# Layer norms with epsilon inside the statistics, fewer filler matmuls, and halves taken apart

## The chip, the cores and the metric

One Trainium2 chip, all 8 cores, one launch. Each core works on one of eight images (16 x 16 tokens of 96 channels) with the same program; nothing is exchanged between cores. The metric is the device time in microseconds of the slowest core. The engines of a core are called PE (TensorE, matmuls and transposes), DVE (VectorE), ACT (ScalarE), POOL (GpSimd) and SP (which issues the DMAs here).

## The reference

Four layers, one after the other, on tokens x of 96 channels:

```
# layer 0: norm, 2D FFT, complex block product, ReLU, inverse FFT, norm, MLP
xs = irfft2(relu(blockproduct(rfft2(ln(x)), w1) + b1));  x = xs + x + mlp(ln(xs))
# layer 1: norm, projection, 3x3 depthwise convolution, mixing by four scans, norm, projection, norm, MLP
m = mix(conv(ln(x) @ w_in + b_in));  x = x + ln(m) @ w_out + b_out;  x = x + mlp(ln(x))
# layer 2: causal attention, then two products with sign weights, each quantised by a group's largest value
t = t + attn(ln(t));  t = t + q(gelu(q(ln(t) @ sign1 + b1)) @ sign2 + b2)
# layer 3: causal attention, then a mixture of four experts, of which two are taken
t = t + attn(ln(t)) + b_proj;  t = t + moe(ln(t))
# ln(x) = (x - mean) / sqrt(var + 1e-5), over the channels
```

## The kernel before

A core holds its 256 tokens as two halves of 128 partitions. Nine layer norms run through it in the order L0A, L0B, L1A, L1M, L1B, A2, F2, A3, MO. Each engine has its own program, written out by hand in order; engines wait for each other on semaphores, and DVE and POOL also wait on their own where an instruction reads what the one before wrote.

A norm is a hand-over between four engines. For each half, DVE's `norm` makes statistics (L811, `bn_stats`, six numbers a token: count, mean and squared deviations of the even and of the odd channels), aggregates them to mean and variance (L814, `bn_aggr`), and adds epsilon to the variance (L817). POOL's `rstd_of` (L1101) raises it to the power -1/2. DVE subtracts and multiplies (L824, `normed`; `mixed` in L1M). PE's `turn` (L335) transposes the normed half; ACT copies the transposed first half to SBUF, DVE the second (`turned_half`). Then PE goes on with products on both (`by_halves`): for each part of the weights in `first` both halves, then the rest. For norms in `APART` DVE runs statistics, aggregate and epsilon of one half and then of the other; for the others it does both statistics, then both aggregates, then both epsilons. `meanwhile` is the copy or sum that updates the residual X, both halves at once, ahead of the first normed half (in L0B ahead of the second).

While PE waits for a norm it issues filler matmuls, `keep_warm(n, bank)` (L324): products of zeros, 512 columns each, into a PSUM bank that nobody reads. They stand in PE's order ahead of the wait: 4 in L0B, 8 in L1A, L1B and MO, 7 in L1M, 5 in A2 and A3, 2 in F2; `turn` also issues one between the two transposes, except in L0B and L1B, where the residual product (`add_residual`, L363) stands there. Two fillers stand ahead of `spread` (L594), by which PE brings the first quantiser's largest value to all partitions, and six behind it.

The second quantiser ends layer 2: DVE finds the largest output (L1026), PE spreads it, DVE derives the bounds, clips both halves in one instruction (L1029, `qy2`), and adds them scaled to X, half by half (L1037). Norm A3 follows at once, on the same engine.

Of the kernel before, what the change touches and what calls it, by code (L numbers as in the profile page):

```python
# [23 lines left out]
P = 128  # L24
# [36 lines left out]
START_WAIT, NORM_WAIT, IDFT_WAIT, ATTN_WAIT = 9, 8, 4, 5  # L61
# [15 lines left out]
NORMS = 9  # L77

# [29 lines left out]
def build_program(nc):  # L108
# [9 lines left out]
    with ctx:  # L118
# [47 lines left out]
        stats, moments = sb("stats", [P, NORMS, HALVES, 6]), sb("moments", [P, NORMS, HALVES, 2])  # L166
# [49 lines left out]
        stats_ready, moments_ready, eps_added = sem("stats_ready"), sem("moments_ready"), sem("eps_added")  # L216
# [57 lines left out]
        APART = (L0B, L1A, L1B, A2)  # L274
# [43 lines left out]
        def _(pe):  # L318
# [10 lines left out]
            def turn(l, opened=None):  # L329

                if l != F2:
                    keep_warm(*((IDFT_WAIT, 0) if l == L0B else (ATTN_WAIT, idle_bank[l]) if l in (A2, A3) else (NORM_WAIT, 4)))
                for t in range(HALVES):
                    pe.wait_ge(normed_ready, HALVES * l + t + 1)
                    nc.tensor.transpose(psum[0:C, turn_banks[l][t], 0:P], normed[:, t, :], ident).then_inc(turn_filled, 1)  # L335
                    if t == 0:
                        if opened is None:
                            keep_warm(1, idle_bank[l])
                        else:
                            add_residual(*opened, start=True)  # L340
# [104 lines left out]
            keep_warm(3, idle_bank[L1A])  # L445
# [20 lines left out]
            keep_warm(NORM_WAIT - 1, 4)  # L466
# [136 lines left out]
            keep_warm(2, 4)  # L603
# [11 lines left out]
            keep_warm(2, 4)  # L615
# [187 lines left out]
        def _(dve):  # L803
            def norm(l, src, dst, ready=None, meanwhile=None):


                for halves in ((0,), (1,)) if l in APART else (range(HALVES),):
                    for t in halves:
                        if ready:
                            ready(t)  # L810
                        nc.vector.bn_stats(stats[:, l, t, :], src(t)).then_inc(stats_ready, 1)  # L811
# [3 lines left out]
                    for t in halves:  # L815
                        dve.wait_ge(moments_ready, HALVES * l + t + 1)
                        nc.vector.tensor_scalar(moments[:, l, t, 1:2], moments[:, l, t, 1:2], LN_EPS, None, ALU.add  # L817
                                                ).then_inc(eps_added, 1)
                for t in range(HALVES):

                    if meanwhile and t == int(l == L0B):
                        meanwhile()
# [23 lines left out]
            def norm_update(l, bank, filled, count, bias=None):  # L846

                def to_sbuf():
                    for t in range(HALVES):
# [13 lines left out]

            dve.wait_ge(x_loaded, 16)
# [15 lines left out]
            def add_to_input():  # L880

                dve.wait_ge(bias_added, 1)
                for t in range(HALVES):
# [141 lines left out]
            outputs = psum[:, QDOWN_BANK:QDOWN_BANK + HALVES, 0:C]  # L1025
# [248 lines left out]
```

## Time and profile before

| | us |
|---|---|
| runs of the kernel before | 114.6 and 116.26, median 115.43 |
| profiled execution, slowest core | 113.71 |
| its span from first to last instruction | 111.9 |
| spans of all eight cores | 108.8 to 111.9 |
| PE busy in the span | 101.7 (91%) |
| of that, the 85 fillers | 25.2 |
| DVE, ACT and POOL busy | 63.9, 38.1, 28.5 |

All times are of the slowest core, core 1, if no other is named. A timeline row gives start and length in us, engine, line, operation, what it writes and reads, its size and count; behind it, in brackets, for how long the engine stood idle and which instruction ended that. Where a row has a count over one, its length goes from the first start to the last end. PE's ends are modelled and matmuls overlap, so on PE starts are to be read rather than ends.

### The profile page before, as it was taken

The page shows a single profiled execution, that of the slowest core. Times are in us where ns is not written, and L with a number is a line of the kernel's source. Part 1 is how long each engine was busy: PE and PEld are TensorE (multiplying, and loading weights), DVE is VectorE, ACT ScalarE, POOL GpSimd, SP SyncE. Part 2 cuts the span into 40 slices and gives each one's busy share as a digit, 9 for nine tenths or more (in the row PEclk, how much of TensorE's full clock was granted, in tenths as well). Part 3 has the DMA queues.
Part 4 walks back from the last instruction along what each step waited for, and adds up shares of the span by engine and source line. Part 5 has one row for each costly group of instructions (what it writes and reads, how often), then busy time and mean ns, then how long its engine had stood idle before and what let it go on. Part 6 is the DMA issues. An engine that isn't in the chain of part 4 may idle for free.

```text
span 111.9 us, 1781 instructions; the slowest of 8 cores (108.8 to 111.9 us)
## 1 busy us (share of the span) xinstructions
PE 101.7 (91%) x653; PEld 67.4 (60%) x653; DVE 63.9 (57%) x212; ACT 38.1 (34%) x113; POOL 28.5 (25%) x48
## 2 busy tenths in 40 slices
PE   6739999999998999999997899989999699999990
PEld 3237434447873995687664475745375447698990
DVE  2505999115886645765478736575749854464241
ACT  5002011030321102149259760045036955083700
POOL 2300799692126006303000203000320110360000
PEclk9999999999999999999999999999999999999999
DMA  1999999997000000000000000000000000000001
GB/s 40 194 224 241 289 408 237 351 333 284 5 0 0 3 6 0 0 0 0 0 0 3 0 6 0 0 0 0 0 3 6 0 0 0 0 6 0 0 0 35
DMA packets 1658, 7.48 MB, mean 67 GB/s; under 512 B 465, under 2 KB 593, under 8 KB 1522
## 3 DMA queue, kind: packets, MB, share of 16 engines
q1 hardware_dynamic: 1650, 7.37, 23.0%
q8 instruction: 5, 0.08, 0.3%
q14 instruction: 3, 0.02, 0.1%
HBM read 7.27 MB, written 0.10 MB: 66 GB/s over the span
## 4 chain that ended last, share of the span: by engine, by line
PE 73%; ACT 9%; DVE 6%; DMA 6%; issue 2%; POOL 0%; SPq 0%; DVEq 0%; ACTq 0%
PE psum L324 12%; ACT probs L766 8%; DMA pack_fft_sb<-pack_fft 6%; PE psum L658 5%; PE psum L450 4%; PE psum L404 4%; PE psum L649 4%; PE psum L410 3%; PE psum L335 3%; PE psum L369 3%; PE psum L394 3%; PE psum L540 3%; PE psum L506 3%; PE psum L377 3%; PE psum L582 2%; PE psum L363 2%
## 5 line engine op out<-in xcount | busy, mean ns | idle before, releaser
L324 PE MATMUL psum<-warm 128*64 128x512 bf16 x85 | 25.2, 421 | 0.9 <-POOL warm L1112 0.9
L1101 POOL TENSOR_TENSOR rstd<-moments,exponent 128x1 f32<-128x1 f32 x18 | 9.8, 551 | 42.6 <-DVE moments L817 42.6
L324 PEld LDWEIGHTS psum<-warm 128*64 128x64 bf16 x85 | 8.7, 116 | 10.7 <-issue 4.0
L766 ACT ACTIVATE probs<-psum,nmax 128x128 f32<-128x128 f32 (+1 forms) x24 | 9.7, 453 | 2.6 <-DVE nmax L960 2.6
L289 POOL TENSOR_TENSOR by_im<-spec_w_sb,spectrum 96x576 f32<-96x576 f32 (+1 forms) x3 | 7.6, 2551 | 7.1 <-DMA spec_w_sb<-spec_w 7.1
L532 PE MATMUL psum<-pack_fft_sb,probs 128*128 128x128 f32 x36 | 6.6, 291 | 2.6 <-ACT probs L766 2.6
L289 DVE TENSOR_TENSOR by_re<-spec_w_sb,spectrum 96x1152 f32<-96x1152 f32 (+1 forms) x4 | 8.8, 2258 | 0.0
L811 DVE BATCH_NORM_STATS2 stats<-psum 128x6 f32<-128x96 f32 (+1 forms) x14 | 3.8, 278 | 6.8 <-PE psum L437 2.1
L532 PEld LDWEIGHTS psum<-pack_fft_sb,probs 128*128 128x128 f32 x36 | 3.7, 140 | 5.8 <-ACT probs L766 4.9
L960 DVE TENSOR_REDUCE nmax<-psum 128x1 f32<-128x128 f32 (+1 forms) x24 | 6.5, 346 | 1.2 <-PE psum L522 1.2
L704 ACT ACT_TABLE_LOAD x5 | 6.4, 1283 | 0.8 <-PEq L1269 0.7
L796 ACT ACTIVATE hidden<-psum,pack_l_sb 128x256 f32<-128x256 f32 x12 | 5.2, 469 | 3.5 <-PE psum L649 2.0
L658 PE MATMUL psum<-pack_l_sb,hidden 128*128 128x96 f32 x48 | 6.0, 275 | 0.0
L658 PEld LDWEIGHTS psum<-pack_l_sb,hidden 128*128 128x128 f32 x48 | 5.8, 192 | 0.2
L1159 POOL COPY rec_wide<-rec 128x256 f32<-128x256 f32 (+1 forms) x4 | 1.4, 345 | 17.5 <-DVE rec L973 17.5
L766 ACT ACTIVATION_READ_ACCUMULATOR probs<-psum,nmax 128x1 f32 x24 | 5.7, 240 | 0.0
L967 DVE COPY probs_t<-psum 128x384 f32<-128x384 f32 x10 | 5.1, 540 | 0.9 <-PE psum L532 0.9
L725 ACT ACTIVATE sums<-psum 128x288 f32<-128x288 f32 x3 | 1.2, 411 | 12.2 <-PE psum L410 12.2
L1085 DVE SCALAR_TENSOR_TENSOR X<-psum,gates,X 128x96 f32<-128x96 f32 x8 | 2.4, 316 | 5.1 <-PE psum L658 5.0
L824 DVE TENSOR_SCALAR normed<-psum,moments,rstd 128x96 f32<-128x96 f32 x12 | 4.5, 373 | 0.9 <-POOL rstd L1101 0.4
L404 PE MATMUL psum<-by_im,pack_fft_sb 96*32 96x144 f32 x48 | 4.7, 448 | 0.0
L700 ACT ACTIVATE normed_t<-psum 96x128 f32<-96x128 f32 x4 | 1.1, 273 | 10.3 <-PE psum L335 10.3
(167 smaller groups left out, 182.9 us busy)
## 6 DMA issues: line engine op xcount, KB each, us to landing
pack_l_sb<-pack_l SPq DMA_DIRECT2D x1, 1802.0 KB, 22.3
spec_w_sb<-spec_w SPq DMA_DIRECT2D x3, 432.0 KB, 9.2
pack_l_sb<-pack_l SPq DMA_DIRECT2D x1, 914.5 KB, 17.4
pack_l_sb<-pack_l SPq DMA_DIRECT2D x1, 898.5 KB, 12.1
pack_l_sb<-pack_l SPq DMA_DIRECT2D x1, 885.5 KB, 14.7
taps_sb<-taps SPq DMA_DIRECT2D x1, 648.0 KB
pack_fft_sb<-pack_fft SPq DMA_DIRECT2D x1, 449.0 KB, 6.2
spec_b_sb<-spec_b SPq DMA_DIRECT2D x1, 108.0 KB, 6.3
```

What stands on the lines that cost most here:

```text
L289: engine.tensor_tensor((by_im if ri else by_re)[:, rows, :], spec_w[:, rows, :], spectrum[:, ri, :].unsqueeze(1).broadcast_to([C, n, POS]) ...
L324: mm(psum[0:WARM, bank, :], warm[:, :], warm[:, :].unsqueeze(1).broadcast_to([P, 512 // WARM, WARM]), start=True, stop=True)
L404: mm(psum[strip(j), SPEC_BANK + i, POS * r:POS * r + POS], block if r else minus_block, by_im[:, 2 * (CHUNK_O * i + j) + 1 - r, :], start= ...
L532: ins = nc.tensor.transpose(psum[:, PROBS_TURN[h], half(n)], probs[:, h, half(n)], ident)
L658: ins = mm(psum[:, edown_bank(e, t), 0:C], hidden[:, e, k, half(t)], e_w2[:, e, k, :], start=(k == 0), stop=(k == HT - 1))
L704: nc.scalar.activation(idle[:, 1:2], idle[:, 0:1], f)
L766: ins = nc.scalar.activation(probs[:, h, cols], psum[:, SCORE_BANKS[h], cols], ACT.Exp, bias=nmax[:, t, h:h + 1], accum_out=prob_sums[:, t ...
L796: nc.scalar.activation(hidden[:, e, k, :], psum[:, n % EUP_BANKS, 0:TOK], ACT.Gelu, bias=e_b1[:, e, k:k + 1]).then_inc(ehidden_ready, 1)
L824: nc.vector.tensor_scalar(dst(t), src(t), moments[:, l, t, 0:1], rstd[:, l, t:t + 1], ALU.subtract, ALU.mult).then_inc(normed_ready, 1)
L960: ins = nc.vector.tensor_reduce(nmax[:, t, h:h + 1], psum[:, SCORE_BANKS[h], cols], AX.X, ALU.max, negate=True)
L967: nc.vector.tensor_copy(probs_t[:, h, :], psum[:, PROBS_TURN[h], 0:BLOCKS]).then_inc(probs_dve, 1)
L1101: nc.gpsimd.tensor_tensor(rstd[:, l, t:t + 1], moments[:, l, t, 1:2], exponent[:, t:t + 1], ALU.pow).then_inc(rstd_ready, 1)
```

## The change

- The statistics get a third tuple per half (count 0, mean 0, squared deviations epsilon times the number of channels). POOL writes it once at the start with three memsets, DVE waits for them ahead of norm L0A. The aggregate then reads nine numbers and its variance contains epsilon; the epsilon instruction is gone and POOL waits for the aggregate.
- Fillers ahead of a turn: L0B 4 to 3, L1A, L1B and MO 8 to 5, L1M 7 to 6, A2 5 to 3, A3 5 to 4, F2 2 to none. The filler between the two transposes is gone everywhere. Behind the turn of L1A there are 5 instead of 3, ahead of the first `spread` 1 instead of 2.
- F2, A3 and MO join the norms that take halves apart. In F2 and MO each half's X update stands ahead of its own normed half. In A3 the clip and the X update of the second quantiser are done half by half inside the norm.

```diff
-START_WAIT, NORM_WAIT, IDFT_WAIT, ATTN_WAIT = 9, 8, 4, 5
+START_WAIT = 9
+NORM_WAIT = {L0B: 3, L1A: 5, L1M: 6, L1B: 5, A2: 3, F2: 0, A3: 4, MO: 5}
...
-        stats, moments = sb("stats", [P, NORMS, HALVES, 6]), sb("moments", [P, NORMS, HALVES, 2])
+        stats, moments = sb("stats", [P, NORMS, HALVES, 9]), sb("moments", [P, NORMS, HALVES, 2])
...
-        APART = (L0B, L1A, L1B, A2)
+        APART = (L0B, L1A, L1B, A2, F2, A3, MO)
+        EARLY = (F2, MO)
...
             def turn(l, opened=None):
-                if l != F2:
-                    keep_warm(*((IDFT_WAIT, 0) if l == L0B else (ATTN_WAIT, idle_bank[l]) if l in (A2, A3) else (NORM_WAIT, 4)))
+                keep_warm(NORM_WAIT[l], 0 if l == L0B else idle_bank.get(l, 4))
                 for t in range(HALVES):
                     pe.wait_ge(normed_ready, HALVES * l + t + 1)
                     nc.tensor.transpose(psum[0:C, turn_banks[l][t], 0:P], normed[:, t, :], ident).then_inc(turn_filled, 1)
-                    if t == 0:
-                        if opened is None:
-                            keep_warm(1, idle_bank[l])
-                        else:
-                            add_residual(*opened, start=True)
+                    if t == 0 and opened is not None:
+                        add_residual(*opened, start=True)
...
             turn(L1A)
-            keep_warm(3, idle_bank[L1A])
+            keep_warm(5, idle_bank[L1A])
...
-            keep_warm(NORM_WAIT - 1, 4)
+            keep_warm(NORM_WAIT[L1M], 4)
...
-            keep_warm(2, 4)
             turn(F2)
...
-            keep_warm(2, 4)
+            keep_warm(1, 4)
             spread(0, 0)
...
-                        nc.vector.bn_stats(stats[:, l, t, :], src(t)).then_inc(stats_ready, 1)
+                        nc.vector.bn_stats(stats[:, l, t, 0:6], src(t)).then_inc(stats_ready, 1)
                     for t in halves:
                         dve.wait_ge(stats_ready, HALVES * l + t + 1)
                         nc.vector.bn_aggr(moments[:, l, t, :], stats[:, l, t, :]).then_inc(moments_ready, 1)
-                    for t in halves:
-                        dve.wait_ge(moments_ready, HALVES * l + t + 1)
-                        nc.vector.tensor_scalar(moments[:, l, t, 1:2], moments[:, l, t, 1:2], LN_EPS, None, ALU.add
-                                                ).then_inc(eps_added, 1)
                 for t in range(HALVES):
-                    if meanwhile and t == int(l == L0B):
-                        meanwhile()
+                    if meanwhile and l in EARLY:
+                        meanwhile((t,))
+                    elif meanwhile and t == int(l == L0B):
+                        meanwhile(range(HALVES))
...
+            dve.wait_ge(eps_tuples, 3)
             dve.wait_ge(x_loaded, 16)
             norm(L0A, x_half, to_normed)
...
-            def clip_down(_):
-                nc.vector.tensor_scalar(qy2[:, :, :], outputs, qtop[:, 1:2], qlow[:, 1:2], ALU.min, ALU.max
+            def clip_down(t):
+                nc.vector.tensor_scalar(qy2[:, t, :], outputs[:, t, :], qtop[:, 1:2], qlow[:, 1:2], ALU.min, ALU.max
                                         ).then_inc(qy2_ready, 1)
             quantiser(1, QSPREAD_BANK, clip_down, (part("l2", "top"), part("l2", "low")))
-            dve.wait_ge(qy2_ready, 1)
             dve.wait_ge(qscaled, 2)
-            for t in range(HALVES):
+            def add_output(t):
+                if t:
+                    clip_down(t)
+                dve.wait_ge(qy2_ready, t + 1)
                 nc.vector.scalar_tensor_tensor(X[:, t, :], qy2[:, t, :], qscale[:, 1:2], X[:, t, :], ALU.mult, ALU.add
                                                ).then_inc(x_updated, 1)
-            norm(A3, x_half, to_normed, lambda t: dve.wait_ge(x_updated, HALVES * (UP_F2 - 1) + t + 1))
+                dve.wait_ge(x_updated, HALVES * (UP_F2 - 1) + t + 1)
+            norm(A3, x_half, to_normed, add_output)
...
                 for t in range(HALVES):
-                    pool.wait_ge(eps_added, HALVES * l + t + 1)
+                    pool.wait_ge(moments_ready, HALVES * l + t + 1)
                     nc.gpsimd.tensor_tensor(rstd[:, l, t:t + 1], moments[:, l, t, 1:2], exponent[:, t:t + 1], ALU.pow
...
             nc.gpsimd.memset(exponent[:, :], -0.5).then_inc(exponent_ready, 1)
+            nc.gpsimd.memset(stats[:, :, :, 6:8], 0.0).then_inc(eps_tuples, 1)
+            nc.gpsimd.memset(stats[:, :, :, 8:9], LN_EPS * C).then_inc(eps_tuples, 1)
+            pool.wait_ge(eps_tuples, 2)
+            nc.gpsimd.memset(stats[:, L1M, :, 8:9], LN_EPS * INNER).then_inc(eps_tuples, 1)
```

## Rows read from the trace of the kernel before

**Rows 1.** The page's chain of waits, shares of the span by line.
```profile
PE psum L324 12%; ACT probs L766 8%; DMA pack_fft_sb<-pack_fft 6%; PE psum L658 5%; PE psum L450 4%; PE psum L404 4%; PE psum L649 4%; PE psum L410 3%; PE psum L335 3%; PE psum L369 3%; PE psum L394 3%; PE psum L540 3%; PE psum L506 3%; PE psum L377 3%; PE psum L582 2%; PE psum L363 2%
```

**Rows 2.** All cores: spans; timeline: start, length, the convolution L450, core 0 then 1.
```profile
core 0: 108.8 us, clock 1.000
core 1: 111.9 us, clock 0.999
...
33.09 4.14 PE L450 MATMUL psum<-tap_w,pieces 97*128 97x192 f32 x24 [0.34 <-DVE pieces L903]
...
36.14 4.14 PE L450 MATMUL psum<-tap_w,pieces 97*128 97x192 f32 x24 [0.34 <-DVE pieces L903]
```

**Rows 3.** Timeline of core 1, turn of L1A: start us, length us, engine, line.
```profile
32.32 0.18 DVE L814 BATCH_NORM_AGGREGATE moments<-stats 128x2 f32<-128x6 f32 x1
32.54 0.15 DVE L817 TENSOR_SCALAR moments<-moments 128x1 f32<-128x1 f32 x1
32.61 0.25 DVE L811 BATCH_NORM_STATS2 stats<-psum 128x6 f32<-128x96 f32 x1
...
32.77 1.12 POOL L1101 TENSOR_TENSOR rstd<-moments,exponent 128x1 f32<-128x1 f32 x2 [4.38 <-DVE moments L817]
...
33.93 0.38 DVE L824 TENSOR_SCALAR normed<-psum,moments,rstd 128x96 f32<-128x96 f32 x1
...
32.30 1.91 PE L324 MATMUL psum<-warm 128*64 128x512 bf16 x8
34.72 0.31 PE L335 MATMUL psum<-pack_fft_sb,normed 128*96 128x128 f32 x1
```

**Rows 4.** Timeline, turn of L0B: first normed half, first transpose.
```profile
27.68 0.37 DVE L824 TENSOR_SCALAR normed<-psum,moments,rstd 128x96 f32<-128x96 f32 x1
...
28.11 0.31 PE L335 MATMUL psum<-pack_fft_sb,normed 128*96 128x128 f32 x1
```

**Rows 5.** Timeline, turn of L1M: weight load of the first transposes, and its wait.
```profile
43.54 0.17 PEld L470 LDWEIGHTS psum<-pack_fft_sb,mixed 128*96 128x96 f32 x2 [0.41 <-DVE mixed L824]
```

**Rows 6.** Timeline, turn of L1B: first aggregate, first transpose.
```profile
45.90 0.18 DVE L814 BATCH_NORM_AGGREGATE moments<-stats 128x2 f32<-128x6 f32 x1
...
47.78 0.31 PE L335 MATMUL psum<-pack_fft_sb,normed 128*96 128x128 f32 x1
```

**Rows 7.** Timeline, turn of A2: first aggregate, second transpose.
```profile
51.70 0.18 DVE L814 BATCH_NORM_AGGREGATE moments<-stats 128x2 f32<-128x6 f32 x1
...
54.17 0.31 PE L335 MATMUL psum<-pack_fft_sb,normed 128*96 128x128 f32 x1
```

**Rows 8.** Timeline, turn of F2: both statistics, second transpose.
```profile
67.08 0.49 DVE L811 BATCH_NORM_STATS2 stats<-psum 128x6 f32<-128x96 f32 x2 [1.02 <-PE psum L582]
...
69.83 0.32 PE L335 MATMUL psum<-pack_fft_sb,normed 128*96 128x128 f32 x1
```

**Rows 9.** Timeline, first quantiser: its maximum, and PE spreading it.
```profile
72.18 0.16 DVE L1015 TENSOR_REDUCE qmax<-qpart 128x1 f32<-128x3 f32 x1
...
72.58 0.32 PE L594 MATMUL psum<-pack_fft_sb,qmax 128*128 128x128 f32 x1
```

**Rows 10.** Timeline, second quantiser and A3: clip, X updates, second transpose.
```profile
77.95 0.48 DVE L1029 TENSOR_SCALAR qy<-psum,qtop,qlow 128x192 f32<-128x192 f32 x1
78.46 0.55 DVE L1037 SCALAR_TENSOR_TENSOR X<-qy,qscale,X 128x96 f32<-128x96 f32 x2
...
81.23 0.32 PE L335 MATMUL psum<-pack_fft_sb,normed 128*96 128x128 f32 x1
```

**Rows 11.** Timeline, turn of MO: both statistics, second transpose.
```profile
94.15 0.49 DVE L811 BATCH_NORM_STATS2 stats<-psum 128x6 f32<-128x96 f32 x2 [1.02 <-PE psum L582]
...
96.69 0.31 PE L335 MATMUL psum<-pack_fft_sb,normed 128*96 128x128 f32 x1
```

**Rows 12.** Stretches: busy us (instructions) by engine, PEclk, DMA; core 3, then 0.
```profile
7.00:11.00 4.00, 3.01 (x10) 2.54 (x11) 1.30 (x2) 0.82 (x3) 0.00 (x0) 0.60 1.05 248
...
56.00:60.00 4.00, 2.71 (x16) 1.52 (x17) 3.43 (x11) 4.00 (x21) 0.40 (x1) 1.00 0.01 2
```

More of the change, by code:

```diff
@@ L214, in build_program @@
         sign_centred, sign_ready, sign_zero = sem("sign_centred"), sem("sign_ready"), sem("sign_zero")
[L216 removed]
+        stats_ready, moments_ready, eps_tuples = sem("stats_ready"), sem("moments_ready"), sem("eps_tuples")
         rstd_ready, normed_ready = sem("rstd_ready"), sem("normed_ready")
@@ L846, in norm_update, with to_sbuf @@
             def norm_update(l, bank, filled, count, bias=None):
-                def to_sbuf():
-                    for t in range(HALVES):
+                def to_sbuf(halves):
+                    for t in halves:
                         new = psum[:, bank + t, 0:C]
@@ L878, in _, with add_to_input @@
             nc.vector.tensor_scalar(dst, src, 0.0, None, ALU.max).then_inc(filtered_dve, 1)
-            def add_to_input():
+            def add_to_input(halves):
                 dve.wait_ge(bias_added, 1)
-                for t in range(HALVES):
+                for t in halves:
                     nc.vector.tensor_tensor(X[:, t, :], psum[:, IDFT_BANK + t, 0:C], X[:, t, :], ALU.add).then_inc(x_updated, 1)
@@ L1025, in _ @@
             outputs = psum[:, QDOWN_BANK:QDOWN_BANK + HALVES, 0:C]
+            def clip_down(t):
+                nc.vector.tensor_scalar(qy2[:, t, :], outputs[:, t, :], qtop[:, 1:2], qlow[:, 1:2], ALU.min, ALU.max
+                                        ).then_inc(qy2_ready, 1)
             nc.vector.tensor_reduce(qmax[:, 1:2], outputs, AX.XY, ALU.max, apply_absolute_value=True).then_inc(qmax_step, 1)
-            def clip_down(_):
-                nc.vector.tensor_scalar(qy2[:, :, :], outputs, qtop[:, 1:2], qlow[:, 1:2], ALU.min, ALU.max
-                                        ).then_inc(qy2_ready, 1)
             quantiser(1, QSPREAD_BANK, clip_down, (part("l2", "top"), part("l2", "low")))
-            dve.wait_ge(qy2_ready, 1)
             dve.wait_ge(qscaled, 2)
-            for t in range(HALVES):
+            def add_output(t):
+                if t:
+                    clip_down(t)
+                dve.wait_ge(qy2_ready, t + 1)
                 nc.vector.scalar_tensor_tensor(X[:, t, :], qy2[:, t, :], qscale[:, 1:2], X[:, t, :], ALU.mult, ALU.add
                                                ).then_inc(x_updated, 1)
-            norm(A3, x_half, to_normed, lambda t: dve.wait_ge(x_updated, HALVES * (UP_F2 - 1) + t + 1))
+                dve.wait_ge(x_updated, HALVES * (UP_F2 - 1) + t + 1)
+            norm(A3, x_half, to_normed, add_output)
             attention_dve(1, A3)
```

## Prediction

> **What bounds the kernel now.** I read the shares of the chain of waits first [rows 1]: the costliest single piece of the chain is L324, the filler matmuls, with 12% of the 111.9 us span. Work that computes nothing stands on the path, so it matters where a filler ends later than the data it covers for. Second, all cores [rows 2]: spans run from 108.8 us (core 0) to 111.9 us (core 1), but from the first convolution to the end core 0 takes 108.8 - 33.09 = 75.7 us and core 1 111.9 - 36.14 = 75.8. So cores differ only in the load stage ahead of it, and what is saved behind it is saved on every core. Third, the timeline around each normalisation, where the reader should follow one pattern [rows 3]: DVE makes statistics, aggregate and epsilon; POOL raises to -1/2 (two halves 1.12); DVE writes normed; PE, which has been issuing fillers, transposes each half, with one filler between the halves.
>
> **Unit prices, all from [rows 3, 4].** The first aggregate ends at 32.50, epsilon starts at 32.54, ends at 32.69, POOL starts at 32.77. Without epsilon POOL starts 0.08 after the aggregate, at 32.58: **0.19 earlier**. Eight fillers take 1.91, so each is worth at most 0.24; as they overlap in the pipeline I take **0.22** (an estimate). POOL's second power ends at 33.89, normed starts 0.04 later; normed ends at 28.05 and PE starts 0.06 later [rows 4]. A DVE instruction that depends on the one ahead starts 0.04 after its end (32.50 to 32.54), one that doesn't can start 0.07 after the other's start (32.54 to 32.61); for aggregates I take 0.10 (an estimate between 0.07 and the full 0.18).
>
> **The change, turn by turn.** Each term is the PE start that releases the next products, before minus after.
>
> L1A: powers 32.58 to 33.70, second normed 33.74 to 34.12, second transpose 34.18. Before it stood at 34.72 [rows 3], although its normed half ended at 34.31: a filler between the halves held it. Five fillers end three times 0.22 earlier and no longer decide. 0.54; behind it five fillers stand where three did, 5 x 0.22 behind a transpose at 34.18, which just meets the convolution's new start (36.14 - 0.54 = 35.60), so I take **0.52**.
>
> L0B: PE waited for normed (28.05, then 28.11), and normed for DVE, which was still at the second half's epsilon [rows 4]. That slot goes: **0.19**. The fillers go from 4 to 3 and stay ahead of it.
>
> L1M (its halves stay together): PE's start at 43.54 is again one on normed [rows 5], fillers and normed ending within 0.02 of each other; one filler fewer is 0.22 and the epsilon 0.19 to 0.22: **0.20**.
>
> L1B, the pattern of L1A with the residual product between the halves: aggregate ends 46.08, power 46.16 to 46.72, normed from about 46.80 (behind the two X updates on DVE) to 47.17, transpose 47.23 instead of 47.78 [rows 6]: **0.55**. Five fillers would end 0.66 earlier than eight, so they don't hold it.
>
> A2: second transpose at the aggregate's start plus L1A's 1.86, 51.70 + 1.86 = 53.56, before 54.17 [rows 7]: 0.61. The first is held by its three fillers and comes only two fillers, 0.43, earlier. The products need both: **0.52**.
>
> F2 now takes its halves apart and has no fillers: first statistics 67.08 to 67.35, aggregate to 67.56, powers 67.64 to 68.76, second normed 68.80 to 69.17, transpose 69.23; before 69.83 [rows 8]. **0.60**. Each half's X update now stands just ahead of its own normed, in time in which DVE would wait for POOL, so it is free; without that cover it would be 0.2 each.
>
> First quantiser: qmax ends at 72.34, plus 0.06 is 72.40; PE's L594 came at 72.58, behind two fillers [rows 9]. With one: **0.18**.
>
> MO as F2: 94.15 + (69.23 - 67.08) = 96.30, before 96.69 [rows 11]: **0.39**.
>
> A3 is the one turn where the edit adds to the path. Before, one 192-wide clip (0.48) from 77.95, both X updates (0.55), statistics, aggregates, epsilons and powers led to the second transpose at 81.23 [rows 10]. After, per half: clip 0.37 (as a 96-wide pass, rows 4), X 0.31 ((0.55 + 0.08)/2, two that overlap by 0.08), statistics 0.25 to 0.27 [rows 3, 8], each 0.04 behind the one before. First aggregate at 79.01; second clip 0.10 later; X, statistics and aggregate end at about 80.34; one power (0.55, half of rows 3's pair) from 80.42; normed 81.01 to 81.35 (0.34: from SBUF a little under rows 4); transpose 81.40. The second half is **0.15 to 0.20 later**: the first half's early power gains nothing, because the product waits for both. I take -0.17. That there is no filler between the halves and four ahead instead of five changes nothing here.
> The Trainium skill, VectorE: DVE Perf Modes (Rules for kernel authors), says that a chained VectorE op pays its drain whatever the semaphores, and to minimise the count of ops. By that the dropped epsilon is right and the second clip wrong; A3's second clip would start at the aggregate's end, and the loss would be 0.25. The row against a full drain is the 0.07 from epsilon to the next statistics [rows 3].
>
> The **third tuple** makes every aggregate read 9 numbers instead of 6, which no row shows. Low bound: nothing; a gain is excluded, since the instruction reads more. High bound: in proportion, half of 0.18, 0.09. Epsilon on one number took 0.15, the aggregate on six 0.18 [rows 3], so three more are worth 0.015; I take that, nine times on the path: **-0.14** (0 to -0.8). The new memsets on POOL and DVE's wait for them lie in the first microseconds, beside the 6% of the span in which the chain waits for the pack_fft load [rows 1]: nothing; L0A's own epsilon is worth nothing for the same reason. Uncovered, three memsets would be about 0.3.
>
> Sum: 0.52 + 0.19 + 0.20 + 0.55 + 0.52 + 0.60 + 0.18 + 0.39 - 0.17 - 0.14 = 2.84, say **2.8 us**. The profiled execution, 113.71 us (111.9 of span and 1.8 around it), becomes 110.9. It was below both runs shown (114.6 and 116.26, median 115.43), whose difference I put on the load stage [rows 2], so the same 2.8 is taken from the median: **112.6 us**, 2.4% less.
>
> **Rivals.** (a) *The aggregate is dear*: at 0.09 each the gain is 2.84 - 0.67 = 2.2 us, 113.3 us, under the bound of 2% (2.3 us, about what a measurement of this kernel tells from no change). For it: a tuple may cost a fixed share; against it: 0.15 for one number shows that most of 0.18 is not per number.
> (b) *Something else is late next*: the consumers of a turn need ACT's half, DVE's half and, at L1A, five fillers. If a third of the four large gains (L1A, L1B, A2, F2, 2.2 together) stays behind such a wait: gain 2.1, 113.3 us. For it: at A2 the fillers, at L1A the five behind the turn are within 0.15 of such a wait by my own sums; against it: both halves of a turn come earlier by about the same, and what follows them moves along.
> (c) *Slower, the clock*. Place: the turns of A2 and F2, next to the attention stages in which PE already idles. Core 3's granted clock was 0.60 of full speed in a stretch in which PE was busy for 3.01 of 4 us [rows 12]: the lower level, 1.2 GHz. If a later stage falls so for its length, PE-bound work such as the 4.14 us convolution [rows 2] doubles. It decides from 2.8 us of doubled work on; two stages of that size give 115.4 - 2.8 + 8.3 = 120.9 us. Against it: in an attention stage core 0 kept 1.00 with PE busy only 2.71 of 4 us [rows 12], and the new gaps at a turn are under 0.5 us.
> The Trainium skill, TensorE: Matmul & The Clock Gate (Part 1), states that the throttled clock is the default and that activity releases it, so fewer fillers would speak for (c). The row of core 3 agrees, that of core 0 bears more idleness at full clock; so the chance stays small.
> (d) *The fillers did not bind*: PE's records are modelled, and a transpose that seems to start behind a filler may have waited for normed in truth. Then only the epsilon's 0.19 is gained, at eight turns: 1.5, 113.9 us. For it: L0B and L1M already wait for normed [rows 4, 5]; against it: 0.41 from normed's end to the transpose at L1A, where L0B has 0.06.
>
> **How the numbers follow.** Forecast (gain 2.3 to 3.4): 0.68. (a) and (b) together 0.18, (d) 0.08, (c) 0.06, a third of it within 2%. The range goes from the forecast on the shortest execution seen, 113.71 - 2.8 = 110.9 (3.4 off the shorter run gives 111.2), over (a), (b) and (d), to (a) on the longer run, 116.26 - 2.2 = 114.1. Faster by over 2%: the forecast and a little of (a) and (b), 0.70; within 2%: 0.26; slower: 0.04.
>
> **What the new profile must show.** No L817-like instruction between aggregate and power, POOL 0.08 behind the aggregate; aggregates of 0.18 to 0.20 (0.27 would be (a)); PE's transposes at L1A, L1B, F2 and MO released by normed, not behind a filler; first to second transpose about 0.55 apart, which is one power; A3's second transpose 3.4 us behind its first clip, not 3.28; 1.00 as granted clock behind the load stage (else (c)); and from the first convolution to the end 75.8 - 2.2 = 73.6 us, since L0B and L1A lie ahead of it. The forecast is wrong if transposes still start right behind a filler, if an aggregate costs 0.25 or more, or if the ACT copies turn out to be what the products wait for.

## The result, and the profile after

| | before | after |
|---|---|---|
| median us of the runs, first chip (lowest to highest) | 116.22 (113.25 to 120.07, 10 runs) | 111.6 (109.58 to 113.17, 11 runs) |
| median us, a second chip | 115.74 (112.97 to 117.17, 11 runs) | 111.15 (109.72 to 113.38, 6 runs) |
| profiled execution, slowest core | 113.71 | 110.29 |
| its span | 111.9 (core 1) | 108.4 (core 6) |
| first transpose of L0B to the end | 83.76 | 80.67 |
| PE busy; of that the fillers | 101.7; 85 for 25.2 | 97.7; 65 for 19.8 |

The changed kernel is faster: 0.9648 of the time before, interval [0.9479, 0.9817], and 0.9761 [0.9677, 0.9844] on the second chip; ratios compare the executions in which no die ran at a lower clock than the other. Both intervals lie below 1 and reach over 0.98, so that it gains is shown, that it gains more than 2% is not. The predicted 112.6 us lay 1.0 above the median measured, inside the range, with a gain of 2.8 us where the profiled executions give 113.71 - 110.29 = 3.4.

The total of a single run scatters by two or three us, because cores leave the load stage at different times. That goes with TensorE's clock there: by the traces the slowest core of both profiles is the one whose granted clock rose for good last, core 1 at 23.0 us before and core 6 at 23.5 after, where core 0's rose at 16.7 and 16.2. The column PEclk of a stretch does not show this (for core 6 it reads 1.00 from 8 to 16 us), but the fillers do; core 0 after, then core 6:

```profile
16.34 0.40 PE L327 MATMUL psum<-warm 128*64 128x512 bf16 x1
16.51 0.64 PE L327 MATMUL psum<-warm 128*64 128x512 bf16 x1
```

A filler takes 0.40 us at the higher of the clock's two levels (2.4 GHz) and 0.64 at the lower (1.2 GHz); core 6's next one, at 24.31, took 0.40. PE was busy for all of 8 to 16 us on both cores, so what makes the rise early or late is not shown.

So I compare by stage: from one PE start to the next, and from L0B's first transpose to the end (the "stage" below). From the turn of L1A on, and wherever the granted clock is 1.00, steps agree within 0.04 us from core to core. The stage became 3.1 to 3.2 us shorter.

First the page's chain of waits, which answers [rows 1].

```profile
ACT probs L764 9%; PE psum L327 7%; DMA pack_fft_sb<-pack_fft 5%; PE psum L656 5%; PE psum L409 4%; PE psum L403 4%; PE psum L647 4%; PE psum L449 4%; PE psum L368 3%; PE psum L393 3%; POOL rstd L1103 3%; PE psum L539 3%; PE psum L505 3%; PE psum L337 3%; PE psum L376 2%
```

The filler line (now L327) falls from 12% to 7%, and POOL's power (L1103), which the list before did not show at all, stands on the chain with 3%. That is the change in one line: turns which waited for a filler now wait for the norm.

The timeline of core 6, turn by turn, answers [rows 2 to 9, 11]. Columns as in those: start, length, engine, line, operation; L809 makes the statistics, L812 is the aggregate, L1103 the power, L820 normed, L327 a filler, L337 the transpose, L593 `spread`. (The convolution's row, L449, is cut off where the view's window ends.)

```profile
27.36 0.33 DVE L820 TENSOR_SCALAR normed<-psum,moments,rstd 128x96 f32<-128x96 f32 x1
...
27.75 0.31 PE L337 MATMUL psum<-pack_fft_sb,normed 128*96 128x128 f32 x1
...
31.98 1.27 PE L327 MATMUL psum<-warm 128*64 128x512 bf16 x5
32.01 0.20 DVE L812 BATCH_NORM_AGGREGATE moments<-stats 128x2 f32<-128x9 f32 x1
32.12 0.23 DVE L809 BATCH_NORM_STATS2 stats<-psum 128x6 f32<-128x96 f32 x1
32.28 1.06 POOL L1103 TENSOR_TENSOR rstd<-moments,exponent 128x1 f32<-128x1 f32 x2 [4.21 <-DVE moments L812]
...
33.30 0.31 PE L337 MATMUL psum<-pack_fft_sb,normed 128*96 128x128 f32 x1
...
33.81 0.31 PE L337 MATMUL psum<-pack_fft_sb,normed 128*96 128x128 f32 x1 [0.20 <-DVE normed L820]
...
35.25 0.92 PE L449 MATMUL psum<-tap_w,pieces 97*128 97x192 f32 x4
...
42.50 0.17 PEld L469 LDWEIGHTS psum<-pack_fft_sb,mixed 128*96 128x96 f32 x2 [0.44 <-DVE mixed L820]
...
44.85 0.20 DVE L812 BATCH_NORM_AGGREGATE moments<-stats 128x2 f32<-128x9 f32 x1
...
46.16 0.31 PE L337 MATMUL psum<-pack_fft_sb,normed 128*96 128x128 f32 x1
...
50.09 0.20 DVE L812 BATCH_NORM_AGGREGATE moments<-stats 128x2 f32<-128x9 f32 x1
...
51.89 0.12 PEld L337 LDWEIGHTS psum<-pack_fft_sb,normed 128*96 128x96 f32 x1 [0.23 <-DVE normed L820]
...
64.95 0.27 DVE L809 BATCH_NORM_STATS2 stats<-psum 128x6 f32<-128x96 f32 x1 [1.02 <-PE psum L581]
...
67.06 0.31 PE L337 MATMUL psum<-pack_fft_sb,normed 128*96 128x128 f32 x1 [0.20 <-DVE normed L820]
...
69.41 0.16 DVE L1012 TENSOR_REDUCE qmax<-qpart 128x1 f32<-128x3 f32 x1
...
69.62 0.32 PE L593 MATMUL psum<-pack_fft_sb,qmax 128*128 128x128 f32 x1
...
91.43 0.27 DVE L809 BATCH_NORM_STATS2 stats<-psum 128x6 f32<-128x96 f32 x1 [1.02 <-PE psum L581]
...
93.54 0.31 PE L337 MATMUL psum<-pack_fft_sb,normed 128*96 128x128 f32 x1 [0.20 <-DVE normed L820]
```

Between aggregate and power there is no instruction left; POOL starts 0.07 behind the aggregate (32.21, 32.28). The second transposes of L1A, F2 and MO carry "0.20 <-DVE normed L820": PE waits for the norm, no longer for a filler. From the first aggregate to the second transpose L1A takes 33.81 - 32.01 = 1.80 us where it took 2.40 [rows 3]; from the first aggregate to the first transpose L1B takes 46.16 - 44.85 = 1.31 where it took 1.88 [rows 6]; from the first statistics to the second transpose F2 and MO both take 2.11 where they took 2.75 and 2.54 [rows 8, 11].

The aggregates as a group (row: line, count, shortest/median/longest in ns), and A3 on core 0, which answers [rows 10].

```profile
L812 DVE BATCH_NORM_AGGREGATE moments<-stats x18: 177/196/197, 3.4 to 92.1; 128x2 f32<-128x9 f32 x18
```

```profile
72.07 0.38 DVE L1025 TENSOR_SCALAR qy<-psum,qtop,qlow 128x96 f32<-128x96 f32 x1
72.56 0.32 DVE L1038 SCALAR_TENSOR_TENSOR X<-qy,qscale,X 128x96 f32<-128x96 f32 x1
...
73.21 0.20 DVE L812 BATCH_NORM_AGGREGATE moments<-stats 128x2 f32<-128x9 f32 x1
73.32 0.34 DVE L1025 TENSOR_SCALAR qy<-psum,qtop,qlow 128x96 f32<-128x96 f32 x1
...
74.79 0.31 PE L337 MATMUL psum<-pack_fft_sb,normed 128*96 128x128 f32 x1 [0.37 <-DVE normed L820]
...
75.58 0.31 PE L337 MATMUL psum<-pack_fft_sb,normed 128*96 128x128 f32 x1 [0.47 <-DVE normed L820]
```

Nine numbers cost 0.196 us where six cost 0.182. In A3 the second transpose comes 75.58 - 72.07 = 3.51 behind the first clip, where it was 3.28, and PE stands idle twice around the first transpose, 0.37 and 0.47 us. What followed on three of the eight cores shows in the stretches of core 0 and core 1 behind it (PE, PEld, DVE, ACT, POOL busy, then PEclk, the granted clock).

```profile
77.00:85.00 8.00, 7.88 (x49) 5.79 (x49) 5.35 (x18) 5.92 (x27) 0.40 (x1) 0.57 0.01 2
```

```profile
77.00:85.00 8.00, 6.77 (x55) 4.51 (x55) 5.66 (x20) 5.05 (x25) 0.98 (x2) 1.00 0.01 2
```

On core 0 the granted clock is 0.57 in the mean, most of the stretch at the lower of its two levels (1.2 GHz instead of 2.4), on core 1 it is 1.00. Core 0's scores and softmax there take 8.23 us instead of 7.50. Cores 4 (0.57) and 7 (0.67) show the same. It did not set this execution's time, since core 6, at 1.00 from 23.5 us to the end, was the slowest; core 7, with the fall, was 0.1 us shorter.

### The profile page after: what moved, and what is told of

It is laid out like the page before. It is cut to its first block, busy times and chain, and to the rows that moved or that the text cites. A ratio compares the mean times of both kernels' runs of the same rounds, so it can differ in the third digit from the quotient of the medians.

```text
span 108.4 us, 1728 instructions; the slowest of 8 cores (106.2 to 108.4 us)
## 1 busy us (share of the span) xinstructions
PE 97.7 (90%) x633; PEld 65.3 (60%) x633; DVE 62.5 (58%) x195; ACT 38.1 (35%) x113; POOL 28.9 (27%) x51
## 4 chain that ended last, share of the span: by engine, by line
PE 67%; ACT 10%; DVE 9%; DMA 5%; issue 3%; POOL 3%; SPq 0%; DVEq 0%; POOLq 0%; ACTq 0%
ACT probs L764 9%; PE psum L327 7%; DMA pack_fft_sb<-pack_fft 5%; PE psum L656 5%; PE psum L409 4%; PE psum L403 4%; PE psum L647 4%; PE psum L449 4%; PE psum L368 3%; PE psum L393 3%; POOL rstd L1103 3%; PE psum L539 3%; PE psum L505 3%; PE psum L337 3%; PE psum L376 2%
## 5 line engine op out<-in xcount | busy, mean ns | idle before, releaser
L1103 POOL TENSOR_TENSOR rstd<-moments,exponent 128x1 f32<-128x1 f32 x18 | 9.7, 550 | 41.4 <-DVE moments L812 41.4
L327 PE MATMUL psum<-warm 128*64 128x512 bf16 x65 | 19.8, 431 | 0.9 <-POOL warm L1114 0.9
L327 PEld LDWEIGHTS psum<-warm 128*64 128x64 bf16 x65 | 6.6, 118 | 8.5 <-issue 3.6
L809 DVE BATCH_NORM_STATS2 stats<-psum 128x6 f32<-128x96 f32 (+1 forms) x14 | 3.8, 272 | 6.9 <-PE psum L436 2.1
L337 PE MATMUL psum<-pack_fft_sb,normed 128*96 128x128 f32 x14 | 4.4, 311 | 1.9 <-DVE normed L820 1.7
L337 PEld LDWEIGHTS psum<-pack_fft_sb,normed 128*96 128x96 f32 x14 | 1.7, 124 | 6.0 <-DVE normed L820 5.9
L820 DVE TENSOR_SCALAR normed<-psum,moments,rstd 128x96 f32<-128x96 f32 x12 | 4.5, 373 | 0.8 <-POOL rstd L1103 0.3
## 6 DMA issues: line engine op xcount, KB each, us to landing
spec_b_sb<-spec_b SPq DMA_DIRECT2D x1, 108.0 KB, 6.0
```

What stands on the lines that cost most here:

```text
L327: mm(psum[0:WARM, bank, :], warm[:, :], warm[:, :].unsqueeze(1).broadcast_to([P, 512 // WARM, WARM]), start=True, stop=True)
L820: nc.vector.tensor_scalar(dst(t), src(t), moments[:, l, t, 0:1], rstd[:, l, t:t + 1], ALU.subtract, ALU.mult).then_inc(normed_ready, 1)
L1103: nc.gpsimd.tensor_tensor(rstd[:, l, t:t + 1], moments[:, l, t, 1:2], exponent[:, t:t + 1], ALU.pow).then_inc(rstd_ready, 1)
```

## Experiments

The theory: epsilon and fillers were one above the other on the same path, so that each part pays only with the other; A3 alone loses. The rivals: the fillers alone did it; the tuple alone did it; the end of the program, not the turns.

**e1, epsilon back.** The changed kernel with the epsilon instruction again.

```diff
-  nc.vector.bn_aggr(moments[:, l, t, :], stats[:, l, t, :]).then_inc(moments_ready, 1)
+  nc.vector.bn_aggr(moments[:, l, t, :], stats[:, l, t, 0:6]).then_inc(moments_ready, 1)
+  for t in halves:
+      dve.wait_ge(moments_ready, HALVES * l + t + 1)
+      nc.vector.tensor_scalar(moments[:, l, t, 1:2], moments[:, l, t, 1:2], LN_EPS, None, ALU.add).then_inc(eps_added, 1)
...
```

> The changed kernel with the epsilon instruction back between aggregate and power and the aggregate on six numbers again; fillers and halves as changed. From L0B's first transpose to the end the profile had 83.7 us before and 80.6 after. My theory (with fewer fillers the norm's own chain sets each turn): every turn behind L0B that is set by normed loses about 0.19 (L1A, L1M, L1B, F2, A3, MO; A2 half of it), 1.2 in all: 81.8. Rival (the fillers were the whole gain, DVE's extra instruction is covered): 80.6, as after. Aggregates 0.18 again, not 0.195.

Measured: 114.53 us (10 runs), ratio 1.0005 [0.9965, 1.0046]; stage 82.23, which is 1.6 more than after. The turn of L1A (core 6):

```profile
29.41 0.18 DVE L812 BATCH_NORM_AGGREGATE moments<-stats 128x2 f32<-128x6 f32 x1
29.62 0.15 DVE L815 TENSOR_SCALAR moments<-moments 128x1 f32<-128x1 f32 x1
29.86 1.13 POOL L1107 TENSOR_TENSOR rstd<-moments,exponent 128x1 f32<-128x1 f32 x2 [4.51 <-DVE moments L815]
...
30.20 0.15 DVE L815 TENSOR_SCALAR moments<-moments 128x1 f32<-128x1 f32 x1
```

POOL starts 0.45 behind the aggregate's start, where it was 0.27 in the fence above, and the pair of powers takes 1.13 instead of 1.06: the second epsilon ends at 30.35, POOL's second power can follow 0.07 to 0.09 behind that, and the first power ends at 30.41. So an epsilon costs about 0.18 + 0.07 = 0.25 at this turn, more than the 0.19 of the prediction. Steps: L1A 5.08 (after 4.84), L1M 3.42 (3.24), L1B 3.50 (3.20), A2's products 3.92 (3.75), F2 4.09 (3.92), A3 5.19 (4.79: there both epsilons lie in DVE's one chain), MO 4.05 (3.83). The ratio looks worse than the stage: on cores 1 and 4 of the profiled execution the clock fell at A3 and cost 2.1 us each (13.27 instead of 11.20 from A3's products to the projection), and others came late out of the load stage (the clock of the slowest, core 2, rose only at 32.2 us).

**e2, the tuple alone** (the kernel before with the third tuple and without the epsilon instruction) and **e3, the fillers alone** (the kernel before with the new counts).

```diff
e2:
-  nc.vector.tensor_scalar(moments[:, l, t, 1:2], moments[:, l, t, 1:2], LN_EPS, None, ALU.add).then_inc(eps_added, 1)
...
+  nc.gpsimd.memset(stats[:, :, :, 8:9], LN_EPS * C).then_inc(eps_tuples, 1)
...
e3:
-  START_WAIT, NORM_WAIT, IDFT_WAIT, ATTN_WAIT = 9, 8, 4, 5
+  NORM_WAIT = {L0B: 3, L1A: 5, L1M: 6, L1B: 5, A2: 3, F2: 0, A3: 4, MO: 5}
...
```

> The kernel before with the third tuple alone: no epsilon instruction, fillers and halves as before. My theory (the fillers end last at most turns): only A3 (0.19) gains behind L0B's transpose, and L0B itself up to 0.14 ahead of it; from L0B's first transpose to the end 83.5 us. Rival (each turn waits for normed, the fillers only seem to be in the way): 0.19 at every turn, 82.4.

> The kernel before with the new filler counts alone, epsilon instruction and halves as before. My theory: each turn then starts on normed as the old chain delivers it: L1A 0.33, L1M 0.02, L1B 0.27, A2 0.36, F2 0.38, the first quantiser 0.22, A3 0.06, MO 0.16: 1.8 together, 81.9 us from L0B's first transpose to the end; with the 0.2 of the tuple alone that is 2.0 of the 3.1, so a third of the gain comes only from both together. Rival (fillers are all): 80.6. Rival (fillers never bound): 83.7. Rival (the clock): a granted clock of 0.5 somewhere behind the load stage.

Measured, e2: 115.54 us (4 runs), stage 83.23. Of the 0.53 gained 0.33 lies behind the last X update; of the 0.20 ahead of it A3 has 0.17 (4.59 to 4.42), and L1A stayed at 5.42, L1B at 3.77, F2 at 4.49. (L0B, ahead of the stage, gained 0.14 on four cores: 2.91 instead of 3.05.) Its L1A shows why (core 1):

```profile
30.37 1.06 POOL L1098 TENSOR_TENSOR rstd<-moments,exponent 128x1 f32<-128x1 f32 x2 [4.34 <-DVE moments L814]
...
32.15 0.40 PE L324 MATMUL psum<-warm 128*64 128x512 bf16 x1
32.48 0.12 PEld L335 LDWEIGHTS psum<-pack_fft_sb,normed 128*96 128x96 f32 x1 [0.23 <-issue]
```

The powers end earlier, and the second transpose still stands behind a filler, waiting for nothing but issue. Measured, e3: 113.64 us, ratio 0.9868 [0.974, 0.9996], stage 82.04 to 82.11, a gain of 1.7: L1A 0.33, L1B 0.27, A2 0.36, F2 0.31, first quantiser 0.25, MO 0.10 net; next to nothing at L1M and A3. Its L1A, the weight loads of the two transposes (core 6):

```profile
33.14 0.12 PEld L335 LDWEIGHTS psum<-pack_fft_sb,normed 128*96 128x96 f32 x1 [0.86 <-DVE normed L820]
33.56 0.12 PEld L335 LDWEIGHTS psum<-pack_fft_sb,normed 128*96 128x96 f32 x1 [0.30 <-DVE normed L820]
```

Here both transposes wait for normed, which still has epsilon ahead of it. So 0.2 for the tuple alone and 1.7 for the fillers alone; with both, and A3 left together (e4 below), the turns up to the last X update give 81.47 - 78.21 = 3.3, of which F2 and MO apart are 0.2 (e6). The 1.2 us that are left belong to neither part: epsilon's steps were hidden under fillers, and once the fillers go they are what PE waits for. Both single-part rivals are out.

**e4, A3 together again**, all else as changed.

```diff
-        APART = (L0B, L1A, L1B, A2, F2, A3, MO)
+        APART = (L0B, L1A, L1B, A2, F2, MO)
...
+                nc.vector.tensor_scalar(qy2[:, :, :], outputs, qtop[:, 1:2], qlow[:, 1:2], ALU.min, ALU.max
```

> The changed kernel with one part undone: A3 takes its halves together again, with one clip and both X updates ahead of the statistics; tuple and fillers as changed. My theory (apart puts the second clip, update, statistics and aggregate behind the first half's on DVE): the stretch from the second quantiser's spread to A3's products, 4.59 us before and 4.79 after, becomes 4.35 to 4.4, and the whole 0.4 us faster than after. Rival (the loss at A3 is of the dearer aggregate, or of the missing filler between the transposes): 4.7 to 4.8, no change.

Measured: 112.15 us, ratio 0.9755 [0.9704, 0.9806]; A3's step 4.42 (after 4.79), its scores 1.72 (1.82), the stage 80.17. Together is 0.46 us better than apart, as core 1 shows:

```profile
73.41 0.48 DVE L1027 TENSOR_SCALAR qy<-psum,qtop,qlow 128x192 f32<-128x192 f32 x1
73.92 0.55 DVE L1035 SCALAR_TENSOR_TENSOR X<-qy,qscale,X 128x96 f32<-128x96 f32 x2
...
75.94 0.32 PE L337 MATMUL psum<-pack_fft_sb,normed 128*96 128x128 f32 x1 [0.18 <-DVE normed L820]
...
76.46 0.32 PE L337 MATMUL psum<-pack_fft_sb,normed 128*96 128x128 f32 x1 [0.20 <-DVE normed L820]
```

The second transpose comes 3.05 behind the clip instead of 3.51. PE's two idle pieces there are 0.18 and 0.20, and no core's clock fell at A3. The ratio itself can't tell this from the changed kernel; the stage does.

**e5, no filler behind the load stage.**

```diff
-NORM_WAIT = {L0B: 3, L1A: 5, L1M: 6, L1B: 5, A2: 3, F2: 0, A3: 4, MO: 5}
+NORM_WAIT = {L0B: 0, L1A: 0, L1M: 0, L1B: 0, A2: 0, F2: 0, A3: 0, MO: 0}
...
-            keep_warm(5, idle_bank[L1A])
...
-            keep_warm(6, 4)
```

> The changed kernel without any filler behind the load stage (turns, quantisers, behind L1A): PE stands idle for 1 to 2 us at every norm and quantiser. My theory (fillers bind in two places only, A2's first transpose by 0.1 and the convolution by 0.03, and the clock holds): from L0B's first transpose to the end 80.4 to 80.5 us instead of 80.6, granted clock 1.00 up to the end on every core once it has risen. Rival (the clock): with PE idle at each turn the granted clock falls to 0.5 somewhere behind the load stage, and PE-bound stretches there double: 84 us or more.

Measured: 122.36 us (before on that chip 116.64), stage 91.96, mean granted clock 0.77 to 0.84 over the eight cores. My theory, 80.4, missed by over 11 us; the rival held. Core 1, two of its stretches, the convolution and then A3 with most of its attention:

```profile
36.00:44.00 8.00, 7.44 (x25) 7.47 (x26) 2.76 (x9) 0.33 (x1) 0.21 (x1) 0.57 0.00 1
...
81.00:98.00 17.00, 14.42 (x73) 10.48 (x74) 10.65 (x37) 6.92 (x30) 2.38 (x5) 0.50 0.00 0
```

In the first the clock is mostly at the lower level, and the convolution's step takes 7.31 instead of 4.00; in the second it is there throughout. Its A3 showed PE idle for 2.24 us ahead of the first transpose. So the fillers that remain are worth 11 us, and the question for each is only whether it outlasts the data.

**e6, F2 and MO together again.**

```diff
-        APART = (L0B, L1A, L1B, A2, F2, A3, MO)
-        EARLY = (F2, MO)
+        APART = (L0B, L1A, L1B, A2, A3)
+        EARLY = ()
```

> The changed kernel with F2 and MO taking their halves together again, both X updates ahead of the first normed half. My theory (apart starts the first power 0.1 earlier, the second follows it): the stretch from A2's projection to F2's products goes from 3.92 to about 4.0 us, MO's from 3.83 to 3.9; 0.1 to 0.2 in all. Rival (apart saves a whole power, 0.5, at each), or (apart is worth nothing, the fillers were all): 4.4 and 4.3, or 3.92 and 3.83.

Measured: 113.06 us (2 runs), F2 4.01 instead of 3.92, MO 3.92 instead of 3.83. Apart is worth 0.09 at each. The clock fell at A3 on cores 5 and 7.

**e7, the filler between the transposes back.**

```diff
+                    if t == 0:
+                        if opened is None:
+                            keep_warm(1, idle_bank[l])
...
```

> The changed kernel with the one filler between the two transposes back (L1A, A2, F2, A3, MO). My theory (the second transpose now comes one power, 0.55, behind the first, and transpose, filler, transpose take 0.58): 0.05 at L1A, F2 and MO, 0.2 to 0.3 at A2, whose transposes stand closer, nothing at A3: 0.4 in all, 81.0 us from L0B's first transpose to the end. Rival (each costs its own 0.24): 1.2, 81.8.

Measured: 113.47 us (1 run), stage 80.74 to 80.94 on the cores with a full clock: 0.1 to 0.3 more than after, half of the 0.4 expected. L1A 4.91 (+0.06), first quantiser 2.37 (+0.06), A2 +0.08 in all, F2, A3 and MO the same. Dropping that filler alone counts for little; it was late only as the last of a row of too many. No core's clock fell at A3.

**e8, three memsets alone.** The kernel before, with three POOL memsets into a tile nobody reads.

```diff
+            nc.gpsimd.memset(spare[:, :, :, 0:2], 0.0).then_inc(spare_set, 1)
+            nc.gpsimd.memset(spare[:, :, :, 2:3], LN_EPS * C).then_inc(spare_set, 1)
...
+            nc.gpsimd.memset(spare[:, L1M, :, 2:3], LN_EPS * INNER).then_inc(spare_set, 1)
```

> The kernel before with nothing but the three POOL memsets and their wait, written into a tile that nobody reads. After DVE's last update the program runs on for 2.29 us before, and in the run with the fillers alone; 1.93 us after, and in the three runs that have the memsets. My theory (POOL's longer program makes its last block of instructions load before the end rather than at it): 1.93 to 1.96 here too, and one more transfer on the instruction queue inside the span, all else as before (81.5 us from L0B's first transpose to DVE's last update). Rival (it is the missing epsilon waits, or the order in which the stores land): 2.29.

Measured: 115.94 us (1 run); from L0B to the last X update 81.50 us, as before (81.47), and from there to the end 1.93 to 1.96 instead of 2.29. So that piece of the gain has nothing to do with norms. The waits of SP (line, releaser, us in total, times, longest), first before:

```profile
SPq L118 <- PEq L118: 0.5, 1, 0.5
```

The same wait after the change:

```profile
SPq L120 <- PEq L120: 0.2, 1, 0.2
```

And in e8, on the list of queues of its page (count, MB, share):

```profile
q14 instruction: 4, 0.03, 0.1%
```

That count is 3 before and in e3, 4 after, in e2, in e8 and in every other run with the memsets, on all eight cores; SP's wait in e8 is 0.2 as after, in e3 0.5 as before. With a few more instructions on POOL one more block of the program is fetched within the span, and the last wait for PE's queue shrinks by 0.3. That a block was otherwise fetched at the very end, on the path, is my reading; the runs show only that the two go together.

**e9, the changed kernel again, e10 and e11**, all four on one chip.

```diff
e9:  -NORM_WAIT = {..., A2: 3, ...}              +NORM_WAIT = {..., A2: 2, ...}
     -keep_warm(5, idle_bank[L1A])               +keep_warm(4, idle_bank[L1A])     (and e4's A3)
e10: -NORM_WAIT = {..., A3: 4, ...}              +NORM_WAIT = {..., A3: 6, ...}
     +if t == 0 and l == A3: keep_warm(1, idle_bank[l])
e11: -START_WAIT = 9                             +START_WAIT = 18                  (and e4's A3)
```

> The changed kernel with the third attention's norm taken together again, one filler fewer ahead of the second attention's norm and one fewer behind the first local turn (the only two places where the trace after shows the first transpose still behind a filler). Theory: the third attention's step 4.42 instead of 4.78 us, its scores 1.72 instead of 1.82, the second attention's products and the convolution each earlier by at most 0.1; from the global norm's first transpose to the end 80.0 us instead of 80.6, no clock fall at the third attention on any core, so some 0.5 to 0.8 us less than the changed kernel and 3 to 3.5% less than the kernel before. Rival: the shorter cover at the second attention lets the granted clock fall there on some cores, at some 0.7 us for each such core, and the gain is gone.

> The changed kernel unaltered, beside the others on the same chip. Theory: 3 to 3.5% less than the kernel before, steps as in its first profile within 0.05 us, and the granted clock at the third attention's products and scores down to 0.5 on some of the eight cores again, at 0.7 us or more on each. Rival: the falls in its first profile were chance, and no core shows one.

> The changed kernel with the third attention's norm still taken apart, but six fillers ahead of its transposes instead of four, and one filler between its two transposes, there alone. Theory (the two gaps of PE of 0.375 and 0.475 us around the first transpose let the clock fall): the step stays at 4.78 to 4.85 us, and no core shows a granted clock of 0.5 at the third attention. Rival (the cause is something else of the apart order): two or three of the eight cores show it again, their products and scores 0.7 us or more longer.

> The changed kernel with the third attention's norm together again and 18 fillers instead of 9 at the start, so that PE has work until the first data have landed. Theory: the granted clock rises once, in the load stage, on every core, and stays; the cores whose clock rose late lose that delay, the eight cores' spans lie within 1 us of each other, and the slowest core is 1 to 2 us shorter. Rival: the load stage is bound by what its transfers bring, or the nine more fillers, at 0.43 us each at the lower clock, hold up the first matmuls of the transform; the span is the same or up to 1 us longer.

Measured, e9: 109.99 us, ratio 0.9682 [0.9608, 0.9756]; stage 79.87 to 80.07, A2's step 3.59 instead of 3.75 (the scores 0.03 later), L1A's 4.83. The changed kernel beside it: 111.15 us, 0.9761 [0.9677, 0.9844], stage 80.68. The intervals overlap, so that e9 is the faster one rests on the stages, 0.65 us; it is the lowest median of the study.

Measured, the changed kernel again: from the turn of L1A on the steps are those of its first profile within 0.01, and the granted clock at A3 was 1.00 on all eight cores. My expectation of falls missed. Ahead of that, cores 0, 5 and 6 did layer 0's MLP at the lower level in part (core 6 at 0.50 from 27.7 to 30.9 us), and cores 0 and 5 are its slowest, 111.5 and 111.6. e10: 110.83 us (1 run), A3's step 4.78 to 4.79, no fall on any core. That agrees with the theory and tells nothing, since the unaltered kernel beside it had none either. Over the whole study, e5 left aside: A3 apart with nothing between its transposes, 7 falls on 32 cores (3 in the first profile, 2 in e1, 2 in e6, none in the second); together, 0 on 56 (before, e2, e3, e4, e8, e9, e11); apart with a filler between, 0 on 16 (e7, e10). By launches that is three of four against none of seven, so that the fall goes with A3 apart is well borne out, though it does not come each time; that the idle pieces cause it, or that a filler between prevents it, is not settled.

Measured, e11: 111.34 us, ratio 0.97 [0.964, 0.976], spans 105.7 to 108.0. The theory fell. On core 2 PE is busy for all of 3 to 10 us, and the clock falls later in the load stage all the same. Its stretches from 10 to 18 us:

```profile
10.00:14.00 4.00, 2.48 (x29) 0.88 (x27) 4.00 (x3) 0.41 (x1) 2.97 (x1) 0.95 1.00 321
14.00:18.00 4.00, 3.77 (x35) 1.96 (x37) 4.00 (x3) 0.41 (x1) 4.00 (x3) 0.50 1.00 298
```

DVE is busy for 4.00 of 4 us, PE for 2.48, then the clock is at its lower level. When a core leaves the load stage stays the largest scatter of this kernel, and I have no run that removes it.

## Why the prediction was right, and where it missed

Gain at each turn in us, as predicted and as measured (the measured ones contain the longer aggregates):

| | predicted | measured | step before, after |
|---|---|---|---|
| L0B | 0.19 | 0.21, or nothing | 3.05, 2.84 (core 0: 3.29, 3.30) |
| L1A | 0.52 | 0.57 | 5.41, 4.84 |
| L1M | 0.20 | 0.19 | 3.43, 3.24 |
| L1B | 0.55 | 0.56 | 3.76, 3.20 |
| A2 | 0.52 | 0.52 | its products 0.43, its scores 0.09 |
| F2 | 0.60 | 0.57 | 4.49, 3.92 |
| first quantiser | 0.18 | 0.25 | 2.56, 2.31 |
| A3 | -0.17 | -0.24 | 4.59, 4.79; scores 1.78, 1.82 |
| MO | 0.39 | 0.37 | 4.25 less 3.83, and 0.05 lost behind |
| longer aggregates | -0.14 | in the rows above | 0.014 to 0.015 each |
| end of the program | none | 0.36 | 2.29, 1.93 |
| sum | 2.84 | 3.36 | |

**The number** came out in part by luck. 112.6 was a median of two runs, 115.43, less 2.8; ten runs give 116.22, and the medians differ by 4.6. So the base was 0.8 too low and, by the medians, the gain 1.8 too small, and the one error cancels part of the other: that is why 112.6 lies only 1.0 off. By the profiles, from which the terms were worked out, 2.84 stands against 3.36, turn by turn as above.

**The mechanism held.** PE waits for normed at L1A, L1B, F2 and MO, the transposes are 0.51 apart (predicted 0.55), the aggregate costs 0.196, so rival (a) is out; rival (d) is out by e3, whose fillers alone gave 1.7. Rival (b), 0.7 kept back by what is late next, shrinks to what e9 gets back by taking its two suspected fillers away: 0.13 at A2, 0.02 at L1A.

**Epsilon's unit price was too low.** "0.19 earlier" left out what stands behind the second epsilon. e1 puts it at 0.17 to 0.30 a turn and 0.40 in A3, where both lie in DVE's one chain. At L1A the second power waited for it: the pair took 1.12 [rows 3] and takes 1.06, which is the 0.05 that this term came out larger. L1B's first transpose hangs on one power only (0.56 for 0.55), and F2 gave 0.57 for 0.60, so there the price made little difference. Among the turns the terms of A3 and of the first quantiser were off by more, 0.07 each.

**First quantiser**, 0.18 against 0.25: qmax's end to PE's start went from 0.24 to 0.05, which is the 0.18; the other 0.06 came and went with the filler between F2's transposes (e7), which the term didn't contain.

**L0B** was right only where POOL is free, after the change on three of eight cores (5 to 7). On core 0, as on cores 1 to 4, POOL multiplies the convolution's weights (`tap_w`, released by their transfer) until the very start of the power:

```profile
20.47 3.52 POOL L1138 TENSOR_TENSOR tap_w<-taps_sb,pack_l_sb 97x576 f32<-97x576 f32 x3 [1.08 <-DMA taps_sb<-taps]
23.96 1.06 POOL L1103 TENSOR_TENSOR rstd<-moments,exponent 128x1 f32<-128x1 f32 x2
```

There a power that may start earlier doesn't, and the epsilon gains nothing. The prediction followed DVE's queue and overlooked POOL's.

**A3.** "The second half is 0.15 to 0.20 later" had the sign and the path, and the second clip did start 0.11 behind the aggregate's start (73.21, 73.32), as the prediction took it. What it lacked: X's update starts 0.11 behind the clip's end in the first half (72.45, 72.56), not 0.04. By the rule on chained ops that the prediction took from the Trainium skill, VectorE: DVE Perf Modes (Rules for kernel authors), the second clip would have started only at the aggregate's end; the row shows it 0.09 before that (73.32, 73.41). That the 0.25 worked out by that rule comes close to the measured 0.24 is luck. And 0.17 was a price against the kernel before: against A3 together and without epsilon (e4) taking it apart costs 0.46.

**The granted clock.** "1.00 behind the load stage" was wrong on three of eight cores in one profile; in the other it was right on all eight from the convolution on. Rival (c) had named A2 and F2, next to the attention; it came at A3, ahead of the attention, and at 0.7 us a core (2.1 on the two cores of e1) rather than 8.3. The Trainium skill, TensorE: Matmul & The Clock Gate (Part 1), says that the throttled clock is the default which activity releases: e5 agrees with it on every core (0.77 to 0.84 in the mean).

**The end of the program** is the one term that the prediction did not have at all. It put the memsets at "nothing"; they brought 0.33 to 0.36 (e2, e8). From the first convolution to the end 108.4 - 35.25 = 73.2 us passed instead of the 73.6 forecast.

**What stays open.** The medians differ by 4.6 us on both chips, the profiled executions by 3.4. I put the rest on the load stage's scatter; no run here isolates it, so that is not shown. Open too are why the clock falls at A3 on some cores, and why the end of the program is shorter.

## What to carry to other kernels

Work hidden under a filler has no price until the filler is cut to fit: tuple alone 0.2, fillers alone 1.7, both together 1.2 us more than the sum. Cut fillers to where the data come, and no further, since without any the same kernel takes 11 us more. Taking halves apart pays a little where each half waits on another engine (F2, MO, 0.09 each), and loses where one engine does the whole chain (A3, 0.46).

## What was not expected of the hardware

- The granted clock fell to its lower level on 7 of 32 cores behind a turn with two idle pieces of PE of only 0.37 and 0.47 us, and on none of 56 with that turn taken together (0.18 and 0.20 in e4). That these pieces are the cause is not shown.
- Three memsets at the start shortened the end of the program by 0.33 us. The Trainium skill, Runtime: NRT & Kernel Launch (Instruction fetch mechanics), says that an engine's sequencer fetches its program block by block with its own transfers, and that crossing into the next block is mostly hidden. The instruction queue's count, 3 or 4 within the span, agrees that blocks are fetched so; the 0.3 us that go with it may be a case that is not hidden, which no run here settles.
- Two powers of 128x1 on POOL overlap by 0.04 (1.06 for two of 0.55) if the second operand is there in time, and not otherwise (1.12).
